# Two of eight batches' products with W2 from split halves in place of float32

### What does this kernel compute?

```
h = relu(batchnorm(agg @ W1.T + b1))      # 256 hidden features, over all 8 x 1024 rows
out = h @ W2.T + b2                       # 256 -> 128
out = batchnorm(out)                      # again over all 8 x 1024 rows
x = x + out
```

### Which lines change?

For the batches at places 4 and 6 of the order (batches 0 and 2), ScalarE computes the relu twice: first rounded to float32r into a buffer of its own (`z_hid_hi`, one buffer for both batches, so that the second batch's waits until the first batch's products are done), then in place as before. The rest, relu less rounded relu, is made by GpSimd for the feature block m = 0 and by DVE for m = 1, each as one operation of 128 x 1024 into `z_hid_lo`. DVE does its block between the last piece of the batch before and the first piece of the split batch. W2 is split once on DVE ahead of the first piece. A piece of these batches is six float32r matmuls: four with the rounded half, then two with the rest. All else stays.

```diff
+SPLIT_HIDDEN = [W2_ORDER[n] for n in (4, 6)]
...
+        def z_rest(eng, nth, b, m):
+
+            eng.wait_ge(z_hi_set, 2 * nth + m + 1)
+            eng.wait_ge(hid_relu, relus(b) - 1 + m)
+            eng.tensor_tensor(z_hid_lo[:, :, m, :], hidden_layer(b)[:, :, m, :], z_hid_hi[:, :, m, :].bitcast(F32),
+                              ALU.subtract).then_inc(z_lo_set[m], 1)
...
+            root_of_variance(0)
+            for nth, b in enumerate(SPLIT_HIDDEN):
+                z_rest(pool, nth, b, 0)
+            root_of_variance(1)
...
+                if b in SPLIT_HIDDEN:
+
+                    if b != SPLIT_HIDDEN[0]:
+                        act.wait_ge(z_ps, NC * W2_ORDER.index(SPLIT_HIDDEN[SPLIT_HIDDEN.index(b) - 1]) + NC)
+                    for m in range(2):
+                        act.activation(z_hid_hi[:, :, m, :], hidden_layer(b)[:, :, m, :], ACT.Relu, scale=bns[:, m:m + 1],
+                                       bias=bnt[:, m:m + 1]).then_inc(z_hi_set, 1)
...
+            split(w2[:, :, :], w2_hi[:, :, :], w2_lo[:, :, :], w2_hi_set, 1, w2_split)
             for n in range(B * NC):
+                if n % NC == 0 and W2_ORDER[n // NC] in SPLIT_HIDDEN:
+                    z_rest(dve, SPLIT_HIDDEN.index(W2_ORDER[n // NC]), W2_ORDER[n // NC], 1)
                 dve.wait_ge(z_ps, n + 1)
...
+                bank = gate_ps[n % 4][:, :]
+                if b in SPLIT_HIDDEN:
+                    nth = SPLIT_HIDDEN.index(b)
+                    pe.wait_ge(w2_split, 1)
+                    for m in range(2):
+                        pe.wait_ge(z_hi_set, 2 * nth + m + 1)
+                        for part in (w2_hi, w2_lo):
+                            pe.matmul(bank, part[:, m, :], z_hid_hi[:, c, m, :], start=m == 0 and part is w2_hi, stop=False)
+                    for m in range(2):
+                        pe.wait_ge(z_lo_set[m], nth + 1)
+                        last = pe.matmul(bank, w2_hi[:, m, :], z_hid_lo[:, c, m, :], start=False, stop=m == 1)
+                else:
+                    for m in range(2):
+
+                        pe.wait_ge(hid_relu, 2 * n + m + 1 if n < NC else 4 + 2 * (n // NC - 1) + m + 1)
+                        last = pe.matmul(bank, w2[:, m, :], hidden_layer(b)[:, c, m, :], start=m == 0, stop=m == 1)
                 last.then_inc(z_ps, 1)
```

More of the change, by code:

```diff
@@ L182, in program @@
         last_hid = nc.alloc_sbuf_tensor_at("last_hidden", [P, 4, CH], F32, offset=base + NT * T * 4)
+        tail_at = base + NT * T * 4 + 4 * CH * 4
+        z_hid_hi = nc.alloc_sbuf_tensor_at("z_hid_hi", [P, NC, 2, CH], F32R, offset=tail_at)
+        z_hid_lo = nc.alloc_sbuf_tensor_at("z_hid_lo", [P, NC, 2, CH], F32R, offset=tail_at + 4 * CH * 4)
+        w2_hi = nc.alloc_sbuf_tensor_at("w2_hi", [P, 2, D], F32R, offset=tail_at + 8 * CH * 4)
+        w2_lo = nc.alloc_sbuf_tensor_at("w2_lo", [P, 2, D], F32R, offset=tail_at + 8 * CH * 4 + 2 * D * 4)
+        assert tail_at + 8 * CH * 4 + 4 * D * 4 <= at[0]
         z_at = at[0]
@@ L322, in program @@
         blocks_masked = sem("blocks_masked")
+        w2_hi_set, w2_split, z_hi_set = sem("w2_hi_set"), sem("w2_split"), sem("z_hi_set")
+        z_lo_set = [sem(f"z_lo_set{m}") for m in range(2)]
         w_hi_ready, w_lo_ready = sem("w_hi_ready"), sem("w_lo_ready")
@@ L350, in program, with relus @@
         y_set, y_t, y_added, y_stored = sem("y_set"), sem("y_t"), sem("y_added"), sem("y_stored")
+        def relus(b):
+            return 4 + 2 * W2_ORDER.index(b)
         def hidden_layer(b):
@@ L454, in _, with root_of_variance @@
             periods(pool, stage)
-            for which in range(2):
+            def root_of_variance(which):
                 pool.wait_ge(bn_step, which + 1)
                 pool.tensor_tensor(bnr[:, :], bnv[:, :], minus_half[:, 0:2], ALU.pow).then_inc(bn_rstd, 1)
+            root_of_variance(0)
+            for nth, b in enumerate(SPLIT_HIDDEN):
+                z_rest(pool, nth, b, 0)
+            root_of_variance(1)
         @block.scalar
```

### Where does the old version spend its time?

The page is one execution under the profiler, slowest core; times in us unless marked ns, Lnnn a source line. Parts: engine busy times, 40 slices in busy tenths (PEclk is TensorE's granted clock), DMA queues, the critical chain, the costliest instruction groups (busy, mean ns, idle before and its releaser), DMA issues.

```text
span 698.7 us, 11776 instructions
## 1 busy us (share of the span) xinstructions
PE 663.5 (95%) x3828; PEld 577.9 (83%) x3828; DVE 503.4 (72%) x1342; ACT 332.9 (48%) x739; POOL 41.8 (6%) x53
## 2 busy tenths in 40 slices
PE   8898997989999999999999999999999999999976
PEld 7677886878898889889999899889988989887435
DVE  5878577478478767877677767876786577777685
ACT  4765435444444535454445445354435454532826
POOL 4011010011001100101001100110010001010000
PEclk9999999899999999999999999999999999999997
DMA  8940000000000100000000100010000000002406
GB/s 317 379 166 1 1 1 0 1 1 1 1 0 1 61 2 1 1 31 31 0 0 0 60 0 0 0 61 0 1 1 1 0 1 1 1 1 66 175 1 240
DMA packets 14426, 28.15 MB, mean 40 GB/s; under 512 B 2352, under 2 KB 3248, under 8 KB 14384
## 3 DMA queue, kind: packets, MB, share of 16 engines
q1 hardware_dynamic: 13952, 27.42, 10.5%
q10 hardware_dynamic: 432, 0.20, 0.1%
HBM read 19.22 MB, written 8.39 MB: 40 GB/s over the span
## 4 chain that ended last, share of the span: by engine, by line
PE 75%; DVE 11%; issue 7%; ACT 3%; POOL 0%; DVEq 0%; POOLq 0%; ACTq 0%
PE bank L1045 12%; PE bank L1030 12%; PE bank L1031 11%; PE bank L962 11%; PE bank L964 11%; PE bank L963 11%; PE bank L992 3%; PE bank L1023 2%; DVE rec L721 1%; ACT cell_tanh L499 1%; ACT gate L494 1%; PE bank L1039 1%; DVE cell L710 1%; DVE cell L707 1%; DVE state_hi L621 1%
## 5 line engine op out<-in xcount | busy, mean ns | idle before, releaser
L494 ACT ACTIVATE gate<-bank,bias 128x258 f32<-128x258 f32 (+1 forms) x392 | 171.3, 505 | 204.7 <-PE bank L964 203.8
L962 PE MATMUL bank<-state_hi,wih_hi 128*128 128x258 f32 (+1 forms) x392 | 121.6, 310 | 6.3 <-DVE state_lo L623 5.8
L963 PE MATMUL bank<-state_lo,wih_hi 128*128 128x258 f32 (+1 forms) x392 | 118.4, 302 | 0.0
L964 PE MATMUL bank<-state_hi,wih_lo 128*128 128x258 f32 (+1 forms) x392 | 118.2, 302 | 0.0
L1030 PE MATMUL bank<-adj_hi,y_hi 128*128 128x512 f32 x240 | 96.9, 404 | 4.3 <-DVE y_hi L621 3.1
L1031 PE MATMUL bank<-adj_lo,y_hi 128*128 128x512 f32 x240 | 96.4, 402 | 0.0
L721 DVE TENSOR_TENSOR rec<-gate,cell_tanh 128x258 f32<-128x258 f32 (+1 forms) x104 | 48.8, 470 | 54.5 <-ACT cell_tanh L499 54.5
L499 ACT ACTIVATE cell_tanh<-cell 128x258 f32<-128x258 f32 (+1 forms) x112 | 50.4, 450 | 71.7 <-DVE cell L710 49.3
L962 PEld LDWEIGHTS bank<-state_hi,wih_hi 128*128 128x128 f32 x392 | 74.5, 190 | 11.8 <-DVE state_lo L623 8.3
L963 PEld LDWEIGHTS bank<-state_lo,wih_hi 128*128 128x128 f32 x392 | 74.8, 191 | 2.6
L964 PEld LDWEIGHTS bank<-state_hi,wih_lo 128*128 128x128 f32 x392 | 74.7, 191 | 0.0
(11 more groups left out here) (162 smaller groups left out, 1164.6 us busy)
## 6 DMA issues: line engine op xcount, KB each, us to landing
hidden_scratch<-hb SPq DMA_DIRECT2D x16, 256.0 KB, 2.0
hidden<-hidden_scratch SPq DMA_DIRECT2D x4, 1024.0 KB, 9.4
out_dram<-xa SPq DMA_DIRECT2D x16, 256.0 KB, 2.0
xa<-adj_t_dram SPq DMA_DIRECT2D x7, 512.0 KB, 8.8
xa<-x_dram SPq DMA_DIRECT2D x7, 512.0 KB, 6.7
rows_over_f<-adj_rows_dram SPq DMA_DIRECT2D x4, 512.0 KB, 5.7
gate<-adj_rows_dram SPq DMA_DIRECT2D x2, 512.0 KB, 9.4
xa<-x_dram SPq DMA_DIRECT2D x2, 256.0 KB, 3.1
```

Source lines behind the costliest of these rows:

```text
L494: act.activation(gate[:, q, st.own], gate_ps[q][:, 0:n], ACT.Tanh if q == CELL else ACT.Sigmoid, bias=bias[:, (st.p - 1) * GATES + q:(st.p ...
L962: pe.matmul(bank, a_hi, b_hi, start=first, stop=False)
L963: pe.matmul(bank, a_hi, b_lo, start=False, stop=False)
L964: return pe.matmul(bank, a_lo, b_hi, start=False, stop=last)
```

### How long did it take before?

| | |
|---|---|
| median of 3 runs | 700.66 us (699.5 to 701.57) |
| the profiled execution | 700.8 us, span 698.7 us |
| TensorE matmul busy | 663.5 us, 95% of the span |
| DVE busy | 503.4 us, 72% |
| ScalarE busy | 332.9 us, 48% |
| GpSimd busy | 41.8 us, 6% |
| 660 to 665 us: TensorE, DVE, ScalarE, GpSimd busy | 5.00, 4.19, 5.00, 0.00 us |
| 670 to 675 us: the same | 5.00, 4.22, 0.00, 0.00 us |

### What was expected?

TensorE was taken to set the pace in the sixteen W2 pieces. The second split batch's piece 3.3 to 4.0 us late, less 0.3 given back by its fellow, made about +3.2 us: 703.9 us, range 701.8 to 706.2.

### Faster or slower?

Change in run time: +0.45%.

The changed kernel took 703.72 us (median of 5 runs, 702.97 to 705.17); the kernel before, beside it, 700.66 us (5 runs). The ratio is 1.0045, 95% interval 1.0031 to 1.0060: slower by about 3.1 us.

What follows compares the result with a forecast made beforehand.

Steps and rivals of the forecast that it cites:

- main cause: In the sixteen W2 pieces, TensorE sets the pace and waits for late halves of the rest: about +3.2 us.
- Six matmuls of 0.23 us in place of 1.72 us a piece: On TensorE, a split piece takes 1.39 us in place of 1.72, saving 1.3 us over four pieces.
- DVE's half stands behind an eviction and statistics: First split batch: DVE delivers at 666.8, TensorE wants it at 665.0; the first split piece ends about 1.5 us later.
- The second split piece ends 3.3 to 4.0 us late: First piece of the second split batch: GpSimd's half arrives at 675.2 to 675.9, making it 3.3 to 4.0 us late.
- the chain that the forecast followed: Second split batch: buffer free about 668.7, two roundings and one relu of 1.14 us to 672.2, then GpSimd's half.
- GpSimd's term: GpSimd's half of the rest, scaled from 0.49 us for 128 elements to 1,024: estimated 3.0 to 3.7 us.

### Why was the prediction right?

The forecast was 703.9 us, 3.2 over the kernel before; 703.72 us were measured, 3.1 over (ratio 1.0045, 1.0031 to 1.0060). Direction, size and main cause held; one term was mis-sized and another missing, and that the two nearly cancelled was luck.

**The main cause: TensorE, which sets the pace of the sixteen pieces, waits for halves of the rest that come late.** With both halves left out the kernel took 699.17 us beside 700.49 for the one before, and the stretch from the first relu to the aggregation of the second statistics (which follows the last piece) took 29.16 us in place of the changed kernel's 33.66. The halves cost 4.50 us, the cheaper matmuls give back 1.07, and 3.43 us more is what the changed kernel shows over the old one's 30.23.

- *Six matmuls of 0.23 us in place of 1.72 us a piece, 1.3 us for four pieces.* Right: pieces were 1.38 us apart where nothing waited. Of 4 x 0.34 = 1.36 us, 1.07 reached the end with both halves left out; the last batch's relu, late behind ScalarE's extra rounding passes, took the other 0.3.
- *DVE's half stands behind an eviction and statistics, and the first split piece ends 1.5 us late.* Right: DVE began to move it out of its bank 18.18 us after the first relu in place of 16.70, 1.48 us late. With the halves of DVE kept and the rest of the delay removed (a second buffer for the rounded half) the stretch still took 32.54 us, 3.38 over the run without rests: three quarters of the cost. With DVE's half one piece earlier as well it took 30.47 us and the kernel 700.43: 2.07 us of the cost was the place in DVE's order alone.
- *The second split piece ends 3.3 to 4.0 us late because buffer, two roundings, relu and GpSimd follow each other.* The lateness was 3.76 us (27.33 in place of 23.57, counted in the same way), but the last link was another. GpSimd's operation was forecast at 3.0 to 3.7 us, scaled from 0.49 us for 128 elements; it took 2.37. Its half was there at 675.73 us; as everything began 1.04 us later in this execution than in the one that the forecast counted from, that is 674.69 against the forecast's 675.2 to 675.9. DVE's half, forecast at 1.22 us, then took 2.33 and ended at 676.82: TensorE's last wait in that piece was for DVE. With GpSimd's half left out, DVE took 1.21 us there and the stretch was 1.12 us shorter; a second buffer, which let GpSimd finish before DVE began, gave the same 1.21 us and the same 1.12 us. In both the piece was still 2.6 us late, so most of its lateness came from the place of DVE's two halves and not from the chain that the forecast followed.

So the step that failed is the size of GpSimd's term, too large by 0.6 to 1.3 us, and the sum came out right because of a term that was left out: DVE's operation stands still while GpSimd's runs, and ended 1.09 us after it. The trace of the kernel before had shown it. There one operation of DVE of that kind and size took 1.48 us where the others took 1.21, with a GpSimd operation beside it (timeline of the kernel before):

```profile
13.96 0.69 DVE L623 TENSOR_TENSOR y_lo<-unsplit,y_hi 128x512 fp32r<-128x512 f32 x1
...
14.44 0.53 POOL L439 TENSOR_TENSOR hb<-xa,ident 128x128 f32<-128x128 f32 x1 [0.80 <-DMA xa<-adj_t_dram]
14.57 1.48 DVE L661 TENSOR_TENSOR adj_lo<-xa,adj_hi 128x1024 fp32r<-128x1024 f32 x1
...
15.74 0.63 POOL L439 TENSOR_TENSOR hb<-xa,ident 128x128 f32<-128x128 f32 x1 [0.77 <-DMA xa<-adj_t_dram]
```

GpSimd's first operation here ends at 14.97 us, DVE's long one at 16.05, 1.08 us later. The other way round, GpSimd's two operations that began while a subtraction of DVE was running took 0.53 and 0.63 us in place of 0.46, and each ended 0.32 us after DVE's (14.65 and 16.05). An odd longest value beside a tight median (1214/1216/1480 ns) deserved a look before the two engines were given one half each.

### What carries over to other kernels?

Giving work to an engine "with idle time" is priced by where the work stands in that engine's order: DVE was idle 0.24 us a piece, and one 1.21 us operation set between an eviction and the piece that needs it made TensorE wait some 1.5 us each time, where the four cheaper pieces gave 1.1 us in all. If a product is to be split, its rest must be ready before the engine that sets the pace arrives, which takes an earlier place in the order and a buffer of its own; even so the time here only came back to that of the kernel before, since DVE then had no idle time left. Two halves of one elementwise job on DVE and GpSimd, both reading two operands from SBUF, did not run side by side: in the second split batch the two halves took from 673.36 to 676.82 us, 3.46 us, where DVE alone would need about 2 x 1.21 = 2.42 us (an estimate).

### What did the runs show of the hardware that was not expected?

- DVE's subtraction of two operands in SBUF (the on-chip memory that holds the tiles; 128 x 1024) took 1.21 us alone. Started while GpSimd's subtraction was running, it ended 1.08 to 1.09 us after GpSimd's end, however early it started: started 1.13 us after GpSimd's in the changed kernel (2.33 us long), 1.41 and 2.08 us after it in the run with two buffers and an earlier half (2.05 and 1.37 us long). GpSimd's own time did not change (2.36 to 2.39 us in all). DVE's evictions out of a bank (0.75 us) and its statistics of one operand (0.69 us) beside GpSimd kept their times. The Trainium skill, SBUF — State Buffer, section "Who interferes with whom", says that a DVE instruction with two SBUF inputs contends with a GpSimd instruction that reads SBUF, that the order of issue decides which of the two blocks, and that a DVE instruction with at most one SBUF input, outside its two-port modes, does not contend with GpSimd. The traces agree with all three: the one that started later ended late in both orders (DVE 1.08 to 1.09 us after GpSimd, GpSimd 0.32 us after DVE), and the evictions and statistics kept their times. Through which ports, no run here shows.
- GpSimd's subtraction of 128 x 1024 took 1.96 times DVE's (2.37 to 1.21 us). Its operation on 128 x 128 took 0.46 us with no subtraction of DVE beside it; the mean of 0.49 us that the forecast scaled up includes the two that DVE held up. A straight line through 0.46 and 2.37 us, an estimate from two points, has 0.19 us fixed and 2.1 ns an element, a larger fixed part than the forecast allowed for. The Trainium skill, GPSIMD Engine Reference, section "Elementwise — side-by-side cycle accounting", gives the same ratio, 1.96, for a float32 addition of 2048 elements; the trace agrees at 1024.
- DVE's eviction with statistics takes 1.38 us a piece when the piece is already there (0.73 and 0.69 us, overlapping a little), against 1.48 us from the start of an eviction to the end of its statistics in the kernel before, and 1.72 us there from one eviction to the next, which waits for TensorE.
